# A macaron block on eight cores: first weights in two parts, routing and gated products moved to later tiles

**Trace summary.** One profiled execution on the slowest core, in us unless ns is written; L12 is line 12 of the kernel. 1 busy time (PEld: TensorE's weight loads), 2 busy tenths in 40 slices (PEclk: granted clock), 3 DMA queues, 4 the chain that ended last, 5 costly groups with the idle time before them and its releaser, 6 DMA issues. The chain is left out here.

```text
span 348.2 us, 5064 instructions; the slowest of 8 cores (340.8 to 348.2 us)
## 1 busy us (share of the span) xinstructions
PE 316.4 (91%) x1630; PEld 245.2 (70%) x1630; DVE 242.6 (70%) x588; ACT 204.2 (59%) x400; POOL 156.7 (45%) x141
## 2 busy tenths in 40 slices
PE   7678988999999998789999999999999989897596
PEld 6456766687787866466776677557766579897595
DVE  2586699958978896897987786505575247894464
ACT  1335455346466433679768956898889735563152
POOL 2644438410211115614657776797556604740021
PEclk9659899999999999999999999999999969999699
DMA  5937602311102501002000300000001419003500
GB/s 149 285 123 208 205 0 61 109 60 60 60 3 75 106 2 46 15 3 61 3 0 1 62 1 2 1 1 2 0 1 18 106 65 281 20 2 45 95 0 15
DMA packets 17753, 20.48 MB, mean 59 GB/s; under 512 B 2176, under 2 KB 13120, under 8 KB 17472
## 3 DMA queue, kind: packets, MB, share of 16 engines
q1 hardware_dynamic: 17168, 19.74, 20.8%
q10 hardware_dynamic: 560, 0.43, 0.4%
HBM read 17.71 MB, written 0.33 MB: 52 GB/s over the span
## 5 line engine op out<-in xcount | busy, mean ns | idle before, releaser
L483 ACT ACTIVATE h_hi_f<-ps_hf 128x512 fp32r<-128x512 f32 (+1 forms) x128 | 62.2, 491 | 85.6 <-PE ps_hf L851 85.5
L430 POOL TENSOR_TENSOR probs_lo<-probs,probs_hi 128x512 fp32r<-128x512 f32 x69 | 88.6, 1299 | 50.8 <-ACT probs_hi L495 28.9
L731 DVE SCALAR_TENSOR_TENSOR h_lo_f<-ps_hf,h_hi_f 128x512 fp32r<-128x512 f32 (+1 forms) x128 | 69.2, 551 | 23.2 <-ACT h_hi_f L483 22.7
L494 ACT ACTIVATE probs<-ps_s 128x512 f32<-128x512 f32 x64 | 38.5, 602 | 19.4 <-PE ps_s L1004 11.7
L495 ACT ACTIVATE probs_hi<-ps_s 128x512 fp32r<-128x512 f32 x64 | 38.4, 600 | 0.0
L846 PE MATMUL ps_hf<-xT_hi,w_hi 128*128 128x512 f32 (+1 forms) x64 | 25.7, 402 | 12.7 <-DVE h_lo_f L731 10.6
L697 DVE CUSTOM_DVE_ANT_0 ps_i<-ps_i,mask_q 128x512 f32<-128x512 f32 x48 | 33.0, 715 | 4.3 <-PE ps_i L915 3.9
L1000 PE MATMUL ps_s<-q_both,k_twice 128*128 128x512 f32 x80 | 32.2, 403 | 1.2 <-ACT probs_hi L495 1.2
L1022 PE MATMUL ps_v<-probs_hi,v_hi 128*66 128x512 f32 x80 | 33.2, 414 | 0.0
L809 POOL TENSOR_TENSOR acc_f<-acc_f,shared 128x512 f32<-128x512 f32 x10 | 13.2, 1316 | 41.4 <-DVE shared L749 41.4
L1026 PE MATMUL ps_v<-probs_lo,v_hi 128*66 128x512 f32 x80 | 31.5, 394 | 0.2 <-POOL probs_lo L430 0.2
(11 more groups left out here) (257 smaller groups left out, 761.6 us busy)
## 6 DMA issues: line engine op xcount, KB each, us to landing
raw<-in_w SPq DMA_DIRECT2D x24, 256.0 KB, 5.4
gate_all<-gate_rows SPq DMA_DIRECT2D x12, 512.0 KB, 4.1
w_last_f<-in_w_last SPq DMA_DIRECT2D x11, 256.0 KB, 5.3
q_max<-q_both SPq DMA_DIRECT2D x4, 512.0 KB, 4.7
raw<-in_wq SPq DMA_DIRECT2D x1, 512.0 KB, 3.5
shared<-in_wo SPq DMA_DIRECT2D x1, 512.0 KB, 3.7
w_last_f<-in_w_last ACTq DMA_DIRECT2D x1, 256.0 KB, 6.5
x_rows<-in_x SPq DMA_DIRECT2D x1, 256.0 KB, 5.4
```

What stands on the lines that cost most here:

```text
L430: ops.tensor_tensor(now.probs_lo[:, n % ATT_LAG, :], now.probs[:, n % ATT_LAG, :], now.probs_hi[:, n % ATT_RING, :].bitcast(F32), ALU.subt ...
L483: nc.scalar.activation(now.h_hi[:, ring(m), 0:width], now.ps_h[m % H_BANKS][:, 0:width], ACT.Relu).then_inc(relu_done, 1)
L494: nc.scalar.activation(now.probs[:, n % ATT_LAG, :], now.ps_s[n % 2][:], ACT.Exp, bias=bias, scale=SCALE)
L731: nc.vector.scalar_tensor_tensor(out=now.h_lo[:, ring(m), 0:width], in0=now.ps_h[m % H_BANKS][:, 0:width], scalar=0.0, in1=now.h_hi[:, rin ...
```

**Old kernel.**

- median of 3 runs: 351.54 us (350.21 to 353.77)
- profiled execution: 350.62 us, span of core 0 348.2 us
- spans of the 8 cores: 340.8 to 348.2 us
- busy in the span: PE, DVE, ACT, POOL: 91%, 70%, 59%, 45%
- granted TensorE clock, core 0, 12.50 to 22.30 us: 0.50
- granted TensorE clock, core 0, 50 to 65 us: 1.00

**Task.**

```python
# x: (4, 1024, 128) float32
x = x + 0.5 * ffn(layernorm(x))
x = x + attention(layernorm(x))      # causal, 16 query heads, 4 key heads, head size 64
x = x + 0.5 * ffn(layernorm(x))      # the same weights

def ffn(x):                          # d_model 128, d_ff 512, 8 experts, top 2
    probs = softmax(x @ Wr)
    top_v, top_i = top_k(probs, 2)
    gates = top_v / sum(top_v)
    cw = sum(gates[:, :, None] * one_hot(top_i, 8), axis=1)
    out = 0
    for e in range(8):
        h = relu(x @ W1[e] + b1[e])
        out = out + cw[:, e:e+1] * (h @ W2[e] + b2[e])
    return out
```

**Patch.** The first expert's W1 arrives as columns 0 to 127 and the rest, with a load, a reduction, an upper and a lower split for each. On VectorE xn is computed after the reduction of the first part, before the splits. The small routing inputs are loaded from ScalarE's queue. The routing product moves behind the second hidden product; its 14 steps are put two to a tile on tiles 0 to 6 of chunk 0. The gated steps of chunk 0 are put back by 7 tiles less e (expert 0 at tile 10, expert 7 at 31, as before), GpSimd's additions three tiles after each, as before. Weights 3 and 4, and the next chunk's norm, move to other tiles, and the gates are stored after the load of weights 6 instead of 5. The warm-up matmuls are 12 and, after the transposes, 2 more, instead of 22.

```diff
@@ -27,6 +27,7 @@
 QPK = HEADS // KV_HEADS
 EPS = 1e-5
 STRUCK = -1e30
+FIRST, REST = slice(0, P), slice(P, FF)
 
 FFN_LAG = (3, 3, 4, 4)
 H_BANKS = 3
@@ -36,7 +37,7 @@
 KEPT = 4
 RAW = 4
 ADDS = EXPERTS - 2
-ADD_LAG = 6
+ADD_LAG = 3
 PAIRS = HEADS // 2
 SUMS_AT = MAX_AT = 96
 VC = HEAD + 2
@@ -44,7 +45,8 @@
 HALVES = SEQ // CHUNK
 ROUTE_STEPS = 14
 NORM_TILES = (TPC, TPC, TPC, TPC, CHUNKS[2], CHUNKS[3])
-WARM_UP = 22
+WARM_UP, WARM_KEEP = 12, 2
+LATE_GATES = (7, 0, 0, 0)
 Y_BANKS = 3
 GATE_SLOTS = 4
 STEPS = [(i, g, kt) for i in range(SLOTS_Q) for g in range(KV_HEADS) for kt in range(2 * i + 2)]
@@ -109,34 +111,45 @@
                 else:
                     self.do(*what)
             self.do("second", s)
+            for e in range(EXPERTS):
+                gated = self.gated_at(c, e)
+                if n == gated:
+                    self.do("gated", c, e)
+                if 1 <= e <= ADDS and n == gated + ADD_LAG:
+                    self.do("add", c, e)
+
+    def gated_at(self, c, e):
+
+        return FSL * e + FSL - 1 + max(0, LATE_GATES[c] - e)
 
     def first_layer(self):
         self.begin((0, 1))
         *stages, last = self.norm(0)
         for what in stages:
             self.do(*what)
+        self.do("first_weights", 0)
+        self.do(*last)
         self.do("weights", 0)
-        self.do(*last)
         self.item("xT", 0)
+        self.do("other_weights", 0)
         self.do("hidden", 0)
-        self.item("logits", 0)
-        self.route(0, range(0, 8))
         self.do("lower", 0)
         self.do("hidden", 1)
-        self.route(0, range(8, 12))
         self.do("lower", 1)
-        self.do("weights", 1)
-        self.route(0, range(12, 14))
+        self.item("logits", 0)
         self.do("hidden", 2)
         self.do("lower", 2)
+        self.do("weights", 1)
         at = {}
 
         def put(n, *what):
             at.setdefault(n, []).append(what)
 
-        for n, e in zip((3, 3, 9, 14, 17, 20), range(2, EXPERTS)):
+        for s in range(14):
+            put(s // 2, "route", 0, s)
+        for n, e in zip((3, 6, 10, 14, 17, 20), range(2, EXPERTS)):
             put(n, "weights", e)
-        for s, what in zip((1, 2, 2, 7, 9), self.norm(1)):
+        for s, what in zip((7, 8, 8, 9, 11), self.norm(1)):
             put(s, *what)
         put(12, "item", "xT", 1)
         put(15, "item", "logits", 1)
@@ -347,10 +360,12 @@
         first_in = [sem(f"first_in{t}") for t in range(TPC)]
         rows_in_sem, small_in, warm_set = sem("rows_in"), sem("small_in"), sem("warm_set")
         other_in_sem, wo_in_sem, own_in = sem("other_in"), sem("wo_in"), sem("own_in")
+        w1_first_in = sem("w1_first_in")
         w1_in_sem, w2_in_sem = ([sem(f"{w}_in{j}") for j in range(2 * EXPERTS - KEPT)] for w in ("w1", "w2"))
         consts, masked = sem("consts"), sem("masked")
         wr_reduced, wr_upper, wr_lower = sem("wr_reduced"), sem("wr_upper"), sem("wr_lower")
-        w1_reduced = sem("w1_reduced")
+        w1_reduced, first_reduced, first_upper, first_lower = (sem(n) for n in ("w1_reduced", "first_reduced", "first_upper",
+                                                                                "first_lower"))
         gates_out = sem("gates_out")
         gate_in = [[sem(f"gate_in{c}_{k}") for k in range(4 if c < HALVES else 2)] for c in range(2 * HALVES)]
         w1_upper, w2_upper, w1_lower, w2_lower = sem("w1_upper"), sem("w2_upper"), sem("w1_lower"), sem("w2_lower")
@@ -465,16 +480,31 @@
 
         def act_weights(act, j):
             e = expert(j)
+            if j == 0:
+
+                act.wait_ge(first_reduced, 1)
+                nc.scalar.activation(now.w[e][0][:, FIRST], now.w1_raw[:, 0, FIRST], ACT.Copy).then_inc(first_upper, 1)
+                return
             act.wait_ge(w1_reduced, j + 1)
             nc.scalar.activation(now.w[e][0][:], now.w1_raw[:, j % RAW, :], ACT.Copy).then_inc(w1_upper, 1)
+            act_second_weights(act, j)
+
+        def act_other_weights(act):
+
+            act.wait_ge(w1_reduced, 1)
+            nc.scalar.activation(now.w[0][0][:, REST], now.w1_raw[:, 0, REST], ACT.Copy).then_inc(w1_upper, 1)
+
+        def act_second_weights(act, j):
+
             act.wait_ge(w2_in_sem[j], 16)
-            nc.scalar.activation(now.w[e][2][:], now.w2_raw[:, j % RAW, :], ACT.Copy).then_inc(w2_upper, 1)
-
-        def reduce_w1(engine, ops, j):
-
-            engine.wait_ge(w1_in_sem[j], 32)
-            raw_rows = now.w1_raw[:, j % RAW, :]
-            ops.tensor_tensor(raw_rows, raw_rows, now.w1_last[:, j % RAW, :], ALU.subtract).then_inc(w1_reduced, 1)
+            nc.scalar.activation(now.w[expert(j)][2][:], now.w2_raw[:, j % RAW, :], ACT.Copy).then_inc(w2_upper, 1)
+
+        def reduce_w1(engine, ops, j, cols=slice(0, FF)):
+
+            engine.wait_ge(w1_first_in if cols == FIRST else w1_in_sem[j], 32)
+            raw_rows = now.w1_raw[:, j % RAW, cols]
+            ops.tensor_tensor(raw_rows, raw_rows, now.w1_last[:, j % RAW, cols],
+                              ALU.subtract).then_inc(first_reduced if cols == FIRST else w1_reduced, 1)
 
         def act_relu(act, m):
             width = CHUNKS[m // HSTEPS] * P
@@ -511,6 +541,8 @@
                     act_read(act, *x)
                 elif what == "weights":
                     act_weights(act, *x)
+                elif what == "other_weights":
+                    act_other_weights(act)
                 elif what == "own_weights":
                     act.wait_ge(own_in, 48)
                     nc.scalar.activation(now.wk_hi[:], now.wk_raw, ACT.Copy)
@@ -518,6 +550,8 @@
                     nc.scalar.activation(now.wv_hi[:], now.wv_raw, ACT.Copy).then_inc(own_upper, 1)
                 elif what == "hidden":
                     act_relu(act, *x)
+                    if x[0] == 0:
+                        act_second_weights(act, 0)
                 elif what == "route" and x[1] == 4:
 
                     act.wait_ge(shift_ready, x[0] + 1)
@@ -717,11 +751,22 @@
 
         def dve_weights(dve, j):
 
+            e = expert(j)
             if j == 0:
-                reduce_w1(dve, nc.vector, j)
+
+                dve.wait_ge(first_upper, 1)
+                nc.vector.tensor_tensor(now.w[e][1][:, FIRST], now.w1_raw[:, 0, FIRST], now.w[e][0][:, FIRST].bitcast(F32),
+                                        ALU.subtract).then_inc(first_lower, 1)
+                reduce_w1(dve, nc.vector, 0, REST)
+                return
             dve.wait_ge(w1_upper, j + 1)
-            e = expert(j)
             nc.vector.tensor_tensor(now.w[e][1][:], now.w1_raw[:, j % RAW, :], now.w[e][0][:].bitcast(F32),
+                                    ALU.subtract).then_inc(w1_lower, 1)
+
+        def dve_other_weights(dve):
+
+            dve.wait_ge(w1_upper, 1)
+            nc.vector.tensor_tensor(now.w[0][1][:, REST], now.w1_raw[:, 0, REST], now.w[0][0][:, REST].bitcast(F32),
                                     ALU.subtract).then_inc(w1_lower, 1)
 
         def dve_lower(dve, m):
@@ -776,6 +821,10 @@
                     dve_route(dve, *x)
                 elif what == "weights":
                     dve_weights(dve, *x)
+                elif what == "first_weights":
+                    reduce_w1(dve, nc.vector, 0, FIRST)
+                elif what == "other_weights":
+                    dve_other_weights(dve)
                 elif what == "own_weights":
                     dve.wait_ge(own_upper, 1)
                     nc.vector.tensor_tensor(now.wk_lo[:], now.wk_raw, now.wk_hi[:].bitcast(F32), ALU.subtract)
@@ -786,8 +835,8 @@
                     dve_lower(dve, *x)
                 elif what == "scores" and x[0] in DVE_LOWER:
                     lower_probs(dve, nc.vector, lo_done_dve, *x)
-                elif what == "second" and x[0] % FSL == FSL - 1:
-                    dve_gated(dve, x[0] // HSTEPS, x[0] % HSTEPS // FSL)
+                elif what == "gated":
+                    dve_gated(dve, *x)
                 elif what == "values" and STEPS[x[0]][2] == 2 * STEPS[x[0]][0] + 1:
                     if STEPS[x[0]][0] == SLOTS_Q - 1:
                         take_values(dve, *x)
@@ -827,10 +876,8 @@
                                             ALU.subtract).then_inc(w2_lower, 1)
                     if x[0] + 1 not in (EXPERTS, 2 * EXPERTS - KEPT):
                         reduce_w1(pool, nc.gpsimd, x[0] + 1)
-                elif what == "second":
-                    c, n = divmod(x[0], HSTEPS)
-                    if n >= FSL + ADD_LAG and (n - ADD_LAG) % FSL == 0:
-                        pool_add(pool, c, (n - ADD_LAG) // FSL)
+                elif what == "add":
+                    pool_add(pool, *x)
                 elif what == "scores" and x[0] not in DVE_LOWER:
                     lower_probs(pool, nc.gpsimd, lo_done, *x)
 
@@ -953,7 +1000,10 @@
                 k = c if c < HALVES else c + HALVES
                 pe.wait_ge(hi_ready, HI[ITEMS["xT", k, 0]])
```

(32 more changed lines are left out.)

**Forecast.** A chain, not an engine, was taken to bound the opening, then the gates; the next chunk's xn at 40.1 us against 46.57 saves 6.5, so 351.5 - 6.5 = 345.0, taken as 345.3 us, range 341.0 to 349.2.

**After the run.** About level: a run takes 0.46% less time than it did.

The changed kernel took 349.84 us (median; the profiled execution 350.05 us, its slowest core 348.3 us) against 351.20 us for the kernel before, run beside it. The ratio is 0.9954 with a 95% interval of 0.9932 to 0.9976: about 1.6 us less, where 6 us less was forecast, and above the forecast range. The ratio compares only executions in which neither die ran slower at a lower clock than the other, so it differs a little from the difference of the medians (1.4 us).

The account below looks back on a forecast made before the run.

Parts of the forecast that it names:

- TensorE's pace for the tiles between the first second-layer product and tile 12: Chunk 0's tiles: with the first gated product at tile 10, TensorE was to run on until tile 12.
- The first hidden product ending near 10.5 us, 3.5 earlier: Opening: xn goes early with a quarter of the weights split, the rest landing near 8.2 us; some 3.5 us gained.
- the 5.5 of the forecast: Opening on VectorE: xn, which ran from 10.30 us behind the weight reduction and split, could go at about 5.5.
- Gate columns at 27.5 us: Routing, done by VectorE between splits: columns at 27.5 us, later than the 23.82 of the kernel before.
- first second-layer product at 20.5 instead of 16.5: Opening, with routing moved behind: first second-layer product near 16.5 us against 22.71, some 6 us earlier.
- First gated product 10.1 us after the columns: Gates, chunk 0: columns usable 10.1 us after they are made, putting the first gated product at 37.6 us.
- xn of the next chunk after the first gated product: VectorE: 0.74 for the product, about 0.7 for one split, 1.1 for xn; xn at 40.1 us against 46.57.
- the shift lasts: Behind the next chunk's xn TensorE sets the pace, so the 6.5 us gained there should last to the end.
- The forecast's way to the other side: VectorE overloaded: gates near 34 us, xn among GpSimd's work (4.06), ending near 49.5; total 354.5 us; slower had chance 0.06.

**Why the prediction missed.**

- The forecast was 345.3 us, 6 us less; measured were 349.84 us, 1.6 us less by the ratio. The direction was right, the size and the range were not.

- **Main cause.** The forecast took TensorE's pace for the tiles between the first second-layer product and tile 12, and put the weights that come through GpSimd at no cost. The change starts the opening's second-layer products 2.5 us earlier (mean 20.5 against 23.1), but GpSimd's queue starts 4.7 us later: its first split stands at 16.5 instead of 11.8, behind the split of expert 0's second weights, which was put behind the first relu on ScalarE. Of the 4.7 us, 2.1 are the small loads of the next item; that the rest is this place is read from the order and the wait, as no run put it back alone. 5.3 us of masks and ones and the work for expert 1 follow before GpSimd reduces expert 2, which ends at 27.1 instead of 22.2. So expert 2's lower part, which before was merely placed late, is ready at 30.5 again (30.7 before), and TensorE, which had no stop for it before, stops 3.0 us (mean; 2.68 on the slowest core). VectorE has a share in that: it starts the lower part 0.7 to 3.4 us (mean 1.5) after the upper one is there, routing steps and other splits standing ahead. The routing steps stand on the tiles behind that stop. With nothing altered but GpSimd's masks and ones, put after expert 2, the mean span of the cores fell from 343.0 to 340.0 us (by 2.2 to 3.7) and the next chunk's xT_hi from 46.0 to 42.8. By the slowest core the gain is smaller, a ratio of 0.9915 against 0.9954, with overlapping intervals.

- **The first hidden product ending near 10.5 us, 3.5 earlier: missed.** xn did come early (7.7 us mean, though not the 5.5 of the forecast, since rows and first weights landed later). But the three small routing loads went to ScalarE's queue, and both VectorE's `wr_less` and ScalarE's routing split stand ahead of xT_hi. On the slowest core `b` was issued at 3.62 us and VectorE waited for it until 13.38. xT_hi came at 12.9 us (mean), later than the 12.2 of before. With the small loads alone put back on the SP queue it came at 10.8, GpSimd's queue and all behind it moved about 2 us, and the mean span fell by 1.3 us. The diff showed this move, and the forecast passed over the order of the waits.

- **Gate columns at 27.5 us: mis-sized; they came at 35.0.** Of the 7.5 us, 4.0 are the later start (first second-layer product at 20.5 instead of 16.5). The rest is two routing steps to a tile at a pace that the late weights set, and on some cores steps stretched beside GpSimd's work. With the 14 routing steps alone put seven to a tile, on tiles 0 and 1, the columns came at 27.2 us and the mean span fell by 1.5 us.

- **First gated product 10.1 us after the columns: misread.** The 10.1 us in the kernel before were taken for the gates' way. But there VectorE stood 3.1 us for expert 3's upper weights, on all eight cores, and on six of them the gated product followed at once; only two cores waited for the gates (2.26 and 0.58 us). So the 10.1 us say when VectorE got there. In the changed kernel it was 8.0 us, with a wait for the gates on seven cores (mean of all 1.6 us). And with the routing steps seven to a tile, where the columns came at the forecast's time (27.2), the product still came at 40.9 and not at 37.6: TensorE's stop for expert 2 was left, 2.2 to 3.0 us, and the gates' store, behind a weight load on the SP queue that waits for expert 2's lower parts, went out 3.5 us after the columns.

- **What the forecast had right.** xn of the next chunk after the first gated product takes 1.10 us instead of 4.06 (mean 1.3). From the first gated product to xn's end it forecast 2.5 us, and 2.5 was measured (43.0 to 45.5). And the shift lasts: 1.4 us at the next chunk's xT_hi, 1.6 us at the end. That is no rule: with the late gated products alone, 3.1 us there became 1.7 us of mean span.

- **Where the 1.6 us come from.** The late gated products alone, on the kernel before, gave a ratio of 0.9942 (0.9916 to 0.9969), the whole change 0.9954 (0.9932 to 0.9976). They do not take away the 3.1 us for expert 3's weights, which are still there; but the product no longer stands ahead of the split that TensorE waits for next, so TensorE stops 1.7 us instead of 2.4 there, and the clock from 36 to 42 us is 1.00 instead of 0.79 (means). The split weights, the early xn and the spread routing show no gain beyond that as they were put together: the start that they gained was lost at expert 2's weights and ahead of the next chunk's xn, where TensorE stopped 2.6 us (0.9 before); on the two cores where VectorE waited 0.5 us or less for the gates that stop was 1.8. That the 1.6 us of the whole change are those of the late products is a likely reading; no run took the late products out of the changed kernel.

- The forecast's way to the other side had the gates near 34 us, which happened, and xn among GpSimd's work again, which did not; so the kernel was not slower.

- Small loads and routing are separate costs: with the loads back on the SP queue and the routing seven steps to a tile together they gave 2.8 us of mean span (about 1.1 to 4.4) against 1.3 and 1.5, and a ratio of 0.9857 (0.9814 to 0.9899), close to the forecast's 0.982. GpSimd's masks and the dense routing are not separate: with the masks put after expert 2 as well the mean span was 340.7, no better than 340.2 with two, because VectorE, full of routing, then had expert 2's lower part ready only at 28.2.

**What to carry to other kernels.**

When work is moved forward in an opening, follow every engine's own queue to the first tile that needs each of its products, the engine off the critical path first: here the start moved by 2.5 us and expert 2's weights by 0.2. A load that moves to another queue is a change of its landing, and what stands behind its wait in each engine's order decides the price, not its size (4 KB here). What an instruction waited for is read from the rows just ahead of it on its engine, not from the time since one of its inputs was made: the gated product here stood behind expert 3's weights. And try a change's parts alone: one of them gave as much as the whole.

**What the runs showed of the hardware.**

- Three loads of 4 KB landed later from ScalarE's queue than from the SP queue, issued at the same times (within 0.05 us). The last of them, in the DMA issues up to 14 us, slowest core before (core 0) and after (core 1) (KB, us from issue to landing):

```profile
b<-in_b SPq DMA_DIRECT2D x1, 4.0 KB, 6.5
```

```profile
b<-in_b ACTq DMA_DIRECT2D x1, 4.0 KB, 9.7
```

  The mean of the cores for this load was 6.8 us before and 8.9 after; for the other two 5.6 and 5.7 before, 6.5 and 6.9 after. Back on the SP queue in the changed kernel, issued 0.5 us later, it took 6.4. The Trainium skill ("DMA: Bandwidth & Descriptors", section "Issuing engines are not separate DMA queues") says that loads of all issuing engines run on the same 16 DMA engines and interleave. Here the loads' landing depended on the queue even so. Whether what else waits in that queue is the reason, no run here separates.

- Some of VectorE's steps stretch while GpSimd works: the comparison of 256 elements took 1.52 us on the slowest core at 25.22, beside GpSimd's split at 25.15 to 26.46, and 0.42 us in the kernel before, beside a GpSimd memset (16.85 to 18.65). On three of the eight cores after it was 1.5 to 1.6 us, on the others 0.42. The next chunk's xn took 4.06 us in the kernel before, with GpSimd's split, reduction and addition running from 42.38 to 46.22, and 1.10 after, with GpSimd idle.

```profile
25.15 1.31 POOL L875 TENSOR_TENSOR w_lo<-raw,w_hi 128x512 fp32r<-128x512 f32 x1
25.22 1.52 DVE L639 TENSOR_TENSOR equal<-logits 128x256 f32<-128x256 f32 x1
```

  The Trainium skill ("GPSIMD Engine Reference", section "1. Specifications") says that the SBUF interfaces are shared with VectorE, with contention for instructions in a 2-port mode or with two SBUF inputs. The trace agrees for the comparison, which has two inputs; in which mode xn ran, no row shows.

- A stop of TensorE can cost twice: on the slowest core after, it was busy 2.54 us of the 6 from 42 to 48 us, and in the 8 us behind them the granted clock was 0.83, so by estimate about 0.17 x 8 = 1.4 us more went. It does not each time: in the kernel before the stop near 33 to 37 us was 2.0 us or more on all eight cores, and from 36 to 42 us the clock was 0.72 to 0.75 on six of them and 1.00 on two; with a stop of 1.7 us it was 1.00 on all eight.
